# First attention: transposes by halves of 64 rows one unit later, their waits inside the scores, row casts on GpSimd

## What was changed

- The transposes of the probabilities (L435) are cut in halves of 64 rows: sixteen instructions for a unit, the two halves of a block one behind the other, each half into a PSUM bank of its own. A view of the transposed tile gives the two copies (L528, L577) their columns.
- Transposes, their copies, the values and the output come one unit later, so a unit passes through the steps j to j-5 where it was j to j-4.
- TensorE's waits for the transposes stand ahead of the last two products of the scores of the same step.
- The cast of the normalised rows to the high part goes from ScalarE (`keep_x_high`) to GpSimd, in `part_rows`.
- The context's transposes and their copy shift by a step.

```diff
+        halves_T = probs_T.rearrange("p u r k n -> p u (r k n)").rearrange("p u (c a n) -> p u a c n", a=2, n=S)
-        ps_pT = s.ps("ps_pT", [P, 2, 2, D])
+        ps_pT = s.ps("ps_pT", [P, 2, 8, S])
...
-        turn = Turns(BODY0, STEPS0, 7)
+        turn = Turns(BODY0, STEPS0, 8)
...
                 def part_rows(i, j, b):
+                    own, other = slice(b * S, (b + 1) * S), slice((1 - b) * S, (2 - b) * S)
+                    pool.wait_ge(xn_ready, t + 1)
+                    wait(pool, q_done, UNITS * (t - 1))
+                    nc.gpsimd.tensor_tensor(x_split[own, k, b, :], xn[own, k, :], one[own].to_broadcast([S, D]),
+                                            ALU.mult).then_inc(x_high, 1)
                     pool.wait_ge(x_high, 2 * t + b + 1)
-                    wait(pool, q_done, UNITS * (t - 1))
...
                         for n, (qp, cp) in enumerate(((0, 0), (1, 0), (0, 1))):
+                            if qb == 1 and n == 2 and exists(i, j - 4):
+                                probs_to_turn(i, j - 4)
...
-                def turn_probs(i, j):
+                def probs_to_turn(i, j):
                     g = BODY0 * i + j
                     pe.wait_ge(probs_ready, g + 1)
                     wait(pe, turned_a, g)
                     wait(pe, turned_d, g)
+
+                def turn_probs(i, j):
                     for r in range(2):
                         for kb in range(2):
                             for qb in range(2):
-                                last = nc.tensor.transpose(ps_pT[:, r, kb, qb * P:(qb + 1) * P],
-                                                           probs[:, j % 4, 2 * r + qb, kb * P:(kb + 1) * P], ident[:])
+                                for half in range(2):
+                                    own = slice(half * S, (half + 1) * S)
+                                    last = nc.tensor.transpose(ps_pT[:, half, 4 * r + 2 * kb + qb, :],
+                                                               probs[own, j % 4, 2 * r + qb, kb * P:(kb + 1) * P],
+                                                               ident[own, own])
...
                     if exists(i, j):
                         score(i, j)
-                    if exists(i, j - 3):
-                        turn_probs(i, j - 3)
+                    elif exists(i, j - 4):
+                        probs_to_turn(i, j - 4)
+                    if exists(i, j - 4):
+                        turn_probs(i, j - 4)
...
-                    if exists(i, j - 4):
-                        values(i, j - 4)
+                    if exists(i, j - 5):
+                        values(i, j - 5)
...
-                def keep_x_high(i, j):
-                    t, k = tile_of(i, j), j // UNITS % 2
-                    act.wait_ge(xn_ready, t + 1)
-                    wait(act, q_done, UNITS * (t - 1))
-                    for b in range(2):
-                        r = slice(b * S, (b + 1) * S)
-                        nc.scalar.copy(x_split[r, k, b, :], xn[r, k, :]).then_inc(x_high, 1)
...
-                    nc.scalar.copy(probs_T[:, j % 2, 0], ps_pT[:, 0]).then_inc(turned_a, 1)
+                    nc.scalar.copy(halves_T[:, j % 2, 0], ps_pT[:, 0]).then_inc(turned_a, 1)
...
-                    nc.vector.tensor_copy(probs_T[:, j % 2, 1], ps_pT[:, 1]).then_inc(turned_d, 1)
+                    nc.vector.tensor_copy(halves_T[:, j % 2, 1], ps_pT[:, 1]).then_inc(turned_d, 1)
```

More of the change, by code:

```diff
@@ L344, in part_rows @@
                     t, k = tile_of(i, j), j // UNITS % 2
+                    own, other = slice(b * S, (b + 1) * S), slice((1 - b) * S, (2 - b) * S)
[3 more added lines that the diff above has]
+                                            ALU.mult).then_inc(x_high, 1)
                     pool.wait_ge(x_high, 2 * t + b + 1)
-                    wait(pool, q_done, UNITS * (t - 1))
-                    own, other = slice(b * S, (b + 1) * S), slice((1 - b) * S, (2 - b) * S)
                     nc.gpsimd.tensor_tensor(x_split[other, k, b, :], xn[own, k, :], x_split[own, k, b, :],
@@ L393, in project @@
                     wait(pe, q_ready, g)
[L394 to L397, removed]
+                    if (j - 4) % UNITS == 7:
+                        wait(pe, ctxT_ready, turn.at_most(tile_of(i, j - 4) + 2, TILES))
+                    if (j - 10) % UNITS == UNITS - 1:
+                        wait(pe, x_updated, tile_of(i, j - 10) + 1)
                     for part in range(2):
@@ L459, in output @@
                     wait(pe, x_updated, t)
-                    pe.wait_ge(q_ready, turn.at_most(BODY0 * i + j + 8, STEPS0))
+                    pe.wait_ge(q_ready, turn.at_most(BODY0 * i + j + 9, STEPS0))
                     for pr in range(4):
@@ L470, in step @@
                         score(i, j)
-                    if exists(i, j - 3):
-                        turn_probs(i, j - 3)
-                    if j % UNITS == 6 and exists(i, j + UNITS):
+                    elif exists(i, j - 4):
+                        probs_to_turn(i, j - 4)
+                    if exists(i, j - 4):
+                        turn_probs(i, j - 4)
+                    if j % UNITS == 7 and exists(i, j + UNITS):
                         turn_context(i, j + UNITS)
-                    out_now = (j - 5) % UNITS == UNITS - 1 and exists(i, j - 5)
+                    out_now = (j - 6) % UNITS == UNITS - 1 and exists(i, j - 6)
                     if exists(i, j + 3) and not out_now:
                         project(i, j + 3)
-                    if exists(i, j - 4):
-                        values(i, j - 4)
+                    if exists(i, j - 5):
+                        values(i, j - 5)
                     if out_now:
-                        output(i, j - 5)
+                        output(i, j - 6)
                         if exists(i, j + 3):
@@ L494, in copy_context @@
                     act.wait_ge(ctxT_done, t + 1)
-                    act.wait_ge(q_done, 1 if isinstance(t, int) and t == 0 else BODY0 * i + j - UNITS + 3)
+                    act.wait_ge(q_done, 1 if isinstance(t, int) and t == 0 else BODY0 * i + j + 3)
                     wait(act, pv_done, UNITS * (t - 1))
                     nc.scalar.copy(ctx_T[:, j // UNITS % 2].rearrange("p k c -> p (k c)"), ps_q[:, 1, :]).then_inc(ctxT_ready, 1)
-                def keep_x_high(i, j):
-                    t, k = tile_of(i, j), j // UNITS % 2
-                    act.wait_ge(xn_ready, t + 1)
-                    wait(act, q_done, UNITS * (t - 1))
-                    for b in range(2):
-                        r = slice(b * S, (b + 1) * S)
-                        nc.scalar.copy(x_split[r, k, b, :], xn[r, k, :]).then_inc(x_high, 1)
                 def keep_q_high(i, j):
@@ L536, in step @@
                 def step(i, j):
-                    if j % UNITS == 7 and exists(i, j + UNITS):
-                        copy_context(i, j + UNITS)
+                    if j % UNITS == 0 and exists(i, j) and not (isinstance(i, int) and BODY0 * i + j == 0):
+                        copy_context(i, j)
                     if exists(i, j + 2):
@@ L542, in step @@
                         exponents(i, j - 1)
[L543 to L550, removed]
+                    if exists(i, j - 4):
+                        copy_turned(i, j - 4)
+                    if j % 2 == 1 and exists(i, j - 5):
+                        copy_heads(i, j - 5)
                 copy_context(0, 0)
@@ L593, in update @@
                     dve.wait_ge(out_done, t + 1)
-                    dve.wait_ge(q_high, turn.at_most(BODY0 * i + j + 9, STEPS0))
+                    dve.wait_ge(q_high, turn.at_most(BODY0 * i + j + 10, STEPS0))
                     nc.vector.scalar_tensor_tensor(x_all[:, t, :], ps_q[:, 1, :], bias0[:, 0:1], x_all[:, t, :],
@@ L605, in step @@
                 def step(i, j):
-                    if (j - 6) % UNITS == UNITS - 1 and exists(i, j - 6):
-                        update(i, j - 6)
+                    if (j - 7) % UNITS == UNITS - 1 and exists(i, j - 7):
+                        update(i, j - 7)
                     if exists(i, j + 2):
                         part_q(i, j + 2)
-                    if (j - 7) % UNITS == UNITS - 1 and exists(i, j - 7):
-                        take_stats(i, j - 7)
+                    if (j - 8) % UNITS == UNITS - 1 and exists(i, j - 8):
+                        take_stats(i, j - 8)
                     if exists(i, j):
@@ L615, in step @@
                         denominators(i, j - 1)
[L616 to L619, removed]
+                    if exists(i, j - 4):
+                        copy_turned(i, j - 4)
+                    if j % 2 == 0 and exists(i, j - 5):
+                        copy_heads(i, j - 5)
                 for j in range(2):
```

## The program it belongs to

```python
def _L0_xattn_ref(x, context, W_q, W_kv, W_out, b_out):
    xs = jnp.swapaxes(x, 1, 2)            # (32, 256, 64)
    cs = jnp.swapaxes(context, 1, 2)      # (32, 256, 64)
    q = xs @ W_q
    k, v = jnp.split(cs @ W_kv, 2, axis=-1)
    # 8 heads of 64
    attn = jnp.einsum('bhqd,bhkd->bhqk', q * scale, k)
    attn = jax.nn.softmax(attn, axis=-1)
    out = jnp.einsum('bhqk,bhkd->bhqd', attn, v)
    out = out.transpose(0, 2, 1, 3).reshape(b, n, INNER) @ W_out + b_out
    return jnp.swapaxes(out, 1, 2)
x = x + _L0_xattn_ref(_layernorm(x), ctx_2048, ...)
x = x + _L0_ffn_ref(...)
x = x + _L1_xattn_ref(...)
x = x + _L1_ffn_ref(...)
```

## The kernel as it stood

| what | value |
|---|---|
| time, median of 3 runs | 1449.76 us (1445.65 to 1450.09) |
| the profiled execution's own time | 1449.7 us |
| its span in the trace | 1447.6 us |
| busy over the span: TensorE, VectorE, ScalarE, GpSimd | 91%, 62%, 59%, 47% |
| first attention in the trace, first score to last output product | 30.9 to 487.1 us |
| units that GpSimd normalised from 120 to 440 us | 91 |
| GpSimd normalising one unit, mean | 1893 ns |
| exponents of a unit on ScalarE, four of | 510 ns each |

### One profiled run, no edit

How to read it: one execution, slowest core, us unless ns; L and a number is a source line. 1 busy time by engine, 2 the same in 40 slices (tenths; PEclk the granted TensorE clock), 3 DMA queues, 4 the chain that set the end, 5 groups by cost and what they waited for, 6 DMA issues and landing times. The chain is left out here.

```text
span 1447.6 us, 31378 instructions
## 1 busy us (share of the span) xinstructions
PE 1314.9 (91%) x9692; PEld 1116.4 (77%) x9692; DVE 895.7 (62%) x1907; ACT 859.8 (59%) x2838; POOL 681.3 (47%) x585
## 2 busy tenths in 40 slices
PE   3999999999999869893389999999999975999998
PEld 2777777777777659672279898888988975999998
DVE  3777777777777556224677677767776754444443
ACT  1988888888888433234266766676666643433332
POOL 2777677767766150003376566656666532300000
PEclk9999999999999869997699999999999995999999
DMA  7500000000000213112000000000000003000000
GB/s 240 164 13 23 11 11 18 14 11 11 22 11 2 89 55 118 37 58 72 26 9 5 4 4 7 4 4 4 7 4 1 1 22 99 8 8 11 11 11 12
DMA packets 41133, 44.93 MB, mean 31 GB/s; under 512 B 4368, under 2 KB 38647, under 8 KB 40816
## 3 DMA queue, kind: packets, MB, share of 16 engines
q1 hardware_dynamic: 39536, 40.04, 8.9%
q0 software_dynamic: 1536, 4.13, 0.9%
HBM read 35.83 MB, written 8.39 MB: 31 GB/s over the span
## 5 line engine op out<-in xcount | busy, mean ns | idle before, releaser
L357 POOL TENSOR_TENSOR probs<-probs,rden 128x1024 f32<-128x1024 f32 x128 | 242.4, 1893 | 125.8 <-DVE rden L589 122.7
L519 ACT ACTIVATE probs<-ps_s,neg_max 128x256 f32<-128x256 f32 x512 | 240.4, 510 | 0.4
L570 DVE TENSOR_REDUCE neg_max<-ps_s 128x4 f32<-128x1024 f32 x128 | 155.7, 1217 | 5.7 <-PE ps_s L422 4.2
L1358 POOL TENSOR_TENSOR a_cos<-a_cos,a_sin 128x512 f32<-128x512 f32 x96 | 124.3, 1295 | 70.2 <-DVE a_sin L1612 68.4
L1542 ACT ACTIVATE a_probs<-a_ps_s,a_neg_max 128x128 f32<-128x128 f32 x256 | 90.6, 366 | 112.0 <-DVE a_neg_max L1619 112.0
L435 PE MATMUL ps_pT<-ident,probs 128*128 128x128 f32 x1024 | 140.2, 280 | 0.5 <-DVE o_w L577 0.5
L448 PE MATMUL ps_o<-o_w,ctx_T 128*64 128x256 f32 x1024 | 138.8, 392 | 0.6 <-ACT heads L534 0.6
L422 PEld LDWEIGHTS ps_s<-ctx_split,q_split 64*128 64x128 f32 x1536 | 101.4, 189 | 47.6 <-issue 43.1
L422 PE MATMUL ps_s<-ctx_split,q_split 64*128 64x256 f32 x1536 | 127.6, 299 | 2.4 <-ACT probs L519 1.5
L435 PEld LDWEIGHTS ps_pT<-ident,probs 128*128 128x128 f32 x1024 | 110.2, 141 | 18.7 <-issue 1.9
L519 ACT ACTIVATION_READ_ACCUMULATOR probs<-ps_s,neg_max 128x1 f32 x512 | 123.2, 241 | 0.0
(11 more groups left out here) (267 smaller groups left out, 3628.6 us busy)
## 6 DMA issues: line engine op xcount, KB each, us to landing
w<-L_ffn_W SPq DMA_DIRECT2D x4, 1408.0 KB, 11.6
ctx_twice<-ctx SPq DMA_DIRECT2D x32, 128.0 KB, 2.7
x_all<-x SPq DMA_DIRECT2D x4, 512.0 KB, 5.7
ctx_tile<-ctx SPq DMA_DIRECT2D x16, 128.0 KB, 2.1
w<-L_ffn_W SPq DMA_DIRECT2D x2, 1024.0 KB, 15.2
expert_rows<-zero SPq DMA_DIRECT2D x16, 128.0 KB, 5.6
o_w<-L_xattn_wo SPq DMA_DIRECT2D x2, 1024.0 KB, 9.0
q_w<-L_xattn_wq SPq DMA_DIRECT2D x1, 2048.0 KB, 7.6
```

The source lines that it names most:

```text
L357: nc.gpsimd.tensor_tensor(p3, p3, rden[:, j % 4, :].unsqueeze(2).to_broadcast([P, 4, D]), ALU.mult).then_inc(probs_ready, 1)
L519: last = nc.scalar.activation(probs[:, j % 4, c, :], ps_s[:, j % 2, c, :], ACT.Exp, bias=neg_max[:, j % 4, c:c + 1], scale=1.0, accum_out= ...
L570: nc.vector.tensor_reduce(neg_max[:, j % 4, :], ps_s[:, j % 2], AX.X, ALU.max, negate=True).then_inc(max_ready, 1)
L1358: nc.gpsimd.tensor_tensor(turned_cos[:, n], turned_cos[:, n], turned_sin[:, n], ALU.add).then_inc(summed_up, 1)
```

## Measured

Run time went down by 2.6%.

The changed kernel takes 1409.24 us in the median (1407.54 to 1413.61), beside 1447.7 us for the kernel before in the same comparison: a ratio of 0.9739, 95% interval 0.9708 to 0.9769. The profiled execution took 1413.61 us, with a span of 1411.9 us. From its first scores to the end of its last output product the first attention runs from 31.36 to 449.14 us, 417.8 us where it was 456.2 (30.93 to 487.08): 38.4 us less. The spans of these two profiled executions differ by 35.7 us (1447.6 and 1411.9), so the whole of the gain lies in the first attention.

The account below looks back on a forecast made before the run. TensorE was taken to bound the first attention. The mean unit would fall from 3.52 to 3.05 to 3.1 us: 0.44 saved, 56 us over 128 units, less 1 to 2 us of drain, giving 1395 us, range 1372 to 1430.

Parts of the forecast that it names:

- TensorE sets the pace: First attention: TensorE bounds the time, busy 79.39 of 80 us between 200 and 280 us.
- The halves overlap, as those of the scores do: Transposes: 64-row halves run together like the scores, where twelve 256-column products take 0.91 us, two full-height ones 0.41.
- Sixteen in pairs take 0.43 to 0.52 us: Transposes of a unit: sixteen paired 64-row ones replace eight taking 0.85 us, saving 0.33 to 0.42 us per unit.
- Waits set inside the scores hide another 0.1 us: TensorE's scores: waits placed there may hide 0.1 us more, some of it exposed at the projection by shorter transposes.
- its 3.05 us: First attention: the time TensorE would want per mean unit after the change, about 3.05 us.
- A mean unit of 3.05 to 3.1 us: First attention: the new mean unit including output product, from 3.52 us before; 0.44 us saved.
- close behind: First attention: ScalarE nearly as full as TensorE, 2.95 us per unit, less about 0.1 for moved row casts.
- ScalarE's relief of 0.1 us a unit: Row casts moving to GpSimd take about 0.1 us per unit off ScalarE; GpSimd rises from 2.52 to about 2.7.
- The strongest way to slower: Transposes: halves don't overlap, sixteen cost 1.05 us, waits hide nothing; 25 us added, 1475 us; chance of slower 0.07.
- Its price for a lone short transpose: Unpaired 64-row transpose: roughly 0.11 us each early in the kernel, taken as 0.065 us at the steady rate.
- The other figure, near 1435 us: Transposes and scores: if the halves don't overlap but the waits do pay, the time is near 1435 us.

## Afterwards

### Why the prediction was right in its direction and too low by 14 us

The main cause of the gain of 38 us is that the transposes of two halves of the rows run at the same time. With full-height transposes put back and all else of the change kept, the kernel took 1445.76 us, 0.9981 of the kernel before; with the same halves in an order that puts neighbours into the same rows, 1442.08 us, 0.9954; changed in full it takes 1409.24 us, 0.9739.

- **TensorE sets the pace.** Right, before and after: 79.39 and 79.02 us busy of 80. What came off TensorE's unit came off the time.
- **The halves overlap, as those of the scores do.** Right. Transposes of one half start 0.062 us apart. When the halves alternate, those of the other half run beside them, and ten begin in the 0.245 us in which five begin when they don't alternate. The Trainium skill, "TensorEngine Tiling (Array Packing)", Key Properties, states that different tiles can load weights and multiply in parallel; this pair of numbers agrees. Each half has a PSUM bank of its own, and no run separates the alternation of the rows from that of the banks.
- **Sixteen in pairs take 0.43 to 0.52 us.** This term, the time of a unit's half-height transposes, is the one that was mis-sized. The steps were right: the sixteenth starts 0.43 us after the first, and one more step of 0.062 us would end at 0.49. But the projection starts only at 0.58, another 0.09 us later, and holds 0.44 us instead of 0.41. The estimate took the steps and left out what follows the last. The full-height transposes showed no such gap: the eighth started 0.82 us after the first, and the projection 0.03 us behind it.
- **Waits set inside the scores hide another 0.1 us.** The 0.09 us came (0.91 to 0.82), but not from the waits alone. With the waits alone moved into the scores, and full-height transposes, the kernel took 1452.79 us, 1.0029 of before, and the distance stayed 0.90 in a plain unit. What differs is the weight loads: half-height ones start 0.72 us after the first load of the scores, under their last products, where full-height ones start after 0.90. From the last score product the first transpose starts after 0.21 us at full height, with the waits in either place, and after 0.12 at half height, which is the step of the scores themselves. So the 0.09 us gained ahead of the transposes is as large as the 0.09 us spent behind them. The forecast said that some of this would show at the projection, but its 3.05 us counts the whole 0.1 as saved. The Trainium skill, "TensorEngine Tiling (Array Packing)", Key Properties, states that a change of tiling mode drains TensorE. The trace fits that at both ends of the transposes, 0.09 us gained where scores and transposes now have the same height and 0.09 us spent where the projection has another. No run here separated it from the size of a load, or from the waits together with the halves.
- **A mean unit of 3.05 to 3.1 us.** It is 3.19 (94 units in 300 us). Times 128, the difference of 0.09 to 0.14 us is 12 to 18 us, the whole miss. One part is the gap behind the transposes. The other is waits on ScalarE and VectorE. The forecast called ScalarE "close behind" and allowed at most 0.05 us a unit for it. By the starts of TensorE's groups from 120 to 420 us distances stretched by such waits add about 0.12 us to the mean unit, where in the kernel before they added about 0.06, all in one unit of eight: some 7 us more over 128 units, an estimate. In the rows below the transposed probabilities are copied out late, because ScalarE's exponents came late, so the next scores wait in their middle for the one buffer of the transposes, and a projection waits for the split query.

The changed kernel's timeline of TensorE, ScalarE's copies and casts, and VectorE's copies, splits and reciprocals (a reciprocal needs the unit's exponents), with rows left out at the dots:

```profile
208.59 0.38 ACT L511 COPY ctx_T<-ps_q 128x256 f32<-128x256 f32 x1
208.85 0.39 ACT L517 CAST q_split<-ps_q 128x256 fp32r<-128x256 f32 x1
209.01 0.65 PE L445 MATMUL ps_pT<-ident,probs 64*128 64x64 f32 x16
209.28 0.42 DVE L565 TENSOR_TENSOR q_split<-ps_q,q_split 128x256 fp32r<-128x256 f32 x1 [1.02 <-ACT q_split L517]
209.83 0.50 PE L403 MATMUL ps_q<-x_split,score_w 128*128 128x256 f32 x2 [0.17 <-DVE q_split L565]
...
211.11 0.18 DVE L591 RECIPROCAL rden<-den 128x4 f32<-128x4 f32 x1 [0.28 <-ACT probs L524]
211.21 0.68 DVE L579 COPY o_w<-ps_pT 128x512 f32<-128x512 f32 x1
211.28 1.14 PE L428 MATMUL ps_s<-ctx_split,q_split 64*128 64x256 f32 x12
212.22 0.68 PE L445 MATMUL ps_pT<-ident,probs 64*128 64x64 f32 x16
```

VectorE's reciprocal waits 0.28 us for the exponents, and its copy of the transposes stands behind it. That copy ends at 211.89, the scores began at 211.28, and the transposes follow after 0.94 us instead of 0.82. The projection at 209.83 starts 0.82 us after the transposes instead of 0.58. This is read from the timeline; no run took these waits away.

- **The casts and the later unit.** The forecast gave them ScalarE's relief of 0.1 us a unit and slack. With the casts back on ScalarE the kernel took 1417.41 us, 0.979 of before, so their move gives about 7 us: in that run's timeline they stand on ScalarE ahead of a query cast for which a projection waits. Without the later unit too it took 1420.87 us, 0.9806, so the later unit itself gives at most a few us.
- **The strongest way to slower, 1475 us if the halves don't overlap.** Too dark. Its price for a lone short transpose, 0.065 us, was scaled down from the weight transposes at the start, where the scores took 1.65 us instead of 0.97, and it held: 0.062 us was measured within a half. But with all eight of one half ahead of all eight of the other, the second half set in 0.25 us after the first, so the sixteen took 0.89 us and not 1.05. The scores held 0.82 us as well, and this order took 1442.08 us, faster than before. The other figure, near 1435 us if the halves don't overlap but the waits pay, doesn't follow from the forecast's own terms: 0.2 us more and 0.1 us less for 128 units is about 1462.

### What to carry to other kernels

A transpose of 128 rows that is split into two of 64 rows each, alternating and into separate PSUM banks, cost 0.58 us a unit instead of 0.85 here, and the alternation (of rows and banks together), not the smaller size, made the gain. Price the neighbours too: where the row height changes between two groups of matmuls the first of the next group came 0.09 us late, and where it no longer changes 0.09 us came back. When the fullest engine is relieved, look at once at which operation of the next engine stands ahead of one that it waits for: moving two casts away was worth a fifth of the gain.

### What was not expected of the hardware

Waits set earlier in TensorE's stream gained nothing with full-height transposes (1.0029, 1.0015 to 1.0043): the distance from scores to transposes stayed 0.90 us, so it was not the waiting instructions that took it. And in the same 64 rows a weight load of 128 columns and its transpose follow the ones before them every 0.062 us, with those of the other half running beside them, though a single load shows as 0.138 us and a single transpose as 0.22.
